# A macaron block on one core: attention, output projection and second feed-forward layer in one block

**Profile.** One profiled execution on the slowest core, in us unless ns is written; L12 is line 12 of the kernel. 1 busy time (PEld: TensorE's weight loads), 2 busy tenths in 40 slices (PEclk: granted clock), 3 DMA queues, 4 the chain that ended last, 5 costly groups with the idle time before them and its releaser, 6 DMA issues. The chain is left out here.

```text
span 1524.3 us, 19531 instructions
## 1 busy us (share of the span) xinstructions
PE 1383.1 (91%) x7017; PEld 886.6 (58%) x7017; DVE 758.0 (50%) x1951; ACT 530.8 (35%) x1003; POOL 277.6 (18%) x305
## 2 busy tenths in 40 slices
PE   4999999999999738999999999983749999999999
PEld 3787788788787512333333333322537878788787
DVE  5433443443441568888888888812342222232212
ACT  3222221121121103777777777781111111111111
POOL 1111141141151310121221211210001111111111
PEclk9999999999999856999999999996879999999999
DMA  5121131021021162233242242208830020020100
GB/s 188 56 71 42 42 87 42 28 68 61 28 64 37 43 99 29 37 53 56 38 70 40 45 64 38 45 10 190 212 130 28 0 84 0 1 83 1 55 1 28
DMA packets 93904, 87.42 MB, mean 57 GB/s; under 512 B 50304, under 2 KB 58496, under 8 KB 93808
## 3 DMA queue, kind: packets, MB, share of 16 engines
q1 hardware_dynamic: 90368, 85.82, 23.2%
q10 hardware_dynamic: 3440, 0.36, 0.2%
HBM read 59.67 MB, written 25.95 MB: 56 GB/s over the span
## 5 line engine op out<-in xcount | busy, mean ns | idle before, releaser
L1499 ACT ACTIVATE probs<-psum 128x512 f32<-128x512 f32 (+1 forms) x608 | 310.0, 580 | 105.6 <-PE psum L1435 99.6
L1420 PE MATMUL psum<-k_stack,q_stack 96*128 96x512 bf16 (+3 forms) x768 | 236.1, 348 | 34.0 <-DMA k_stack<-k_parts 24.4
L1525 DVE CUSTOM_DVE_ANT_0 masked_scores<-psum,mask 128x128 bf16<-128x128 f32 (+3 forms) x512 | 232.5, 484 | 43.8 <-PE psum L1420 39.4
L1435 PE MATMUL psum<-q_stack,k_stack 98*128 98x512 bf16 (+1 forms) x608 | 217.7, 374 | 6.9 <-ACT probs L1499 3.6
L1522 DVE TENSOR_REDUCE rowmax<-psum 128x1 f32<-128x512 f32 x256 | 175.9, 687 | 10.1 <-PE psum L1420 8.8
L1420 PEld LDWEIGHTS psum<-k_stack,q_stack 96*128 96x128 bf16 x768 | 73.0, 99 | 168.8 <-DVE rowmax L1525 84.5
L1451 PE MATMUL psum<-probs,v_ones 128*32 128x512 f32 (+3 forms) x1536 | 163.5, 498 | 0.6 <-POOL probs L1407 0.3
L1407 POOL TENSOR_SCALAR_AFFINE_SELECT probs<-probs 128x512 f32<-128x512 f32 x128 | 81.5, 637 | 398.7 <-ACT probs L1499 398.7
L1197 DVE SCALAR_TENSOR_TENSOR ffn_hid<-ffn_hid,psum 128x512 f32<-128x512 f32 (+1 forms) x44 | 30.2, 686 | 193.0 <-ACT ffn_hid L1159 193.0
L1435 PEld LDWEIGHTS psum<-q_stack,k_stack 98*128 98x128 bf16 x608 | 58.5, 98 | 107.1 <-ACT probs L1499 77.6
L1091 POOL TENSOR_TENSOR ffn_hidL<-ffn_hid,ffn_hidH 128x512 fp32r<-128x512 f32 (+1 forms) x44 | 57.0, 1296 | 319.3 <-ACT ffn_hidH L1165 319.3
(11 more groups left out here) (147 smaller groups left out, 2552.9 us busy)
## 6 DMA issues: line engine op xcount, KB each, us to landing
q_stack<-q_parts SPq DMA_DIRECT2D x96, 128.0 KB, 4.3
q_parts<-parts SPq DMA_DIRECT2D x48, 128.0 KB, 1.8
ffn_x<-L_attn_x SPq DMA_DIRECT2D x4, 1024.0 KB, 5.9
ffn_res<-L_attn_x SPq DMA_DIRECT2D x4, 1024.0 KB, 7.3
x<-ffn_res SPq DMA_DIRECT2D x16, 256.0 KB, 2.0
context<-ctx_out SPq DMA_DIRECT2D x64, 64.0 KB, 2.2
ctx_sb<-context SPq DMA_DIRECT2D x4, 1024.0 KB, 7.3
recip_sb<-recips SPq DMA_DIRECT2D x32, 128.0 KB, 9.0
```

What stands on the lines that cost most here:

```text
L1420: nc.tensor.matmul(psum[:, SM + n % SRING, 0:keys], q[0:SROWS, slot, hh, P * qt:P * qt + P], k[0:SROWS, slot, k0:k0 + keys], start=True, s ...
L1435: nc.tensor.matmul(st_tile(g, n), k[0:MROWS, slot, P * kt:P * kt + P], q[0:MROWS, slot, hh:hh + heads, q0:q0 + w], start=True, stop=True). ...
L1499: nc.scalar.activation(probs[:, u % PROBS, hh:hh + heads, 0:units[u][2]], st_tile(g, a), ACT.Exp, scale=DH ** -0.5).then_inc(st_free, 1)
L1525: nc.vector.tensor_tensor_reduce(out=unused[:, n % SRING, 0:keys], in0=scores, in1=mask[:, BANK - keys:BANK], scale=1.0, scalar=NEG, op0=A ...
```

**Timings so far.**

| | before |
|---|---|
| time, median of 3 (lowest to highest) | 1525.04 us (1522.52 to 1530.24) |
| profiled execution: its time, its span | 1526.26 us, 1524.3 us |
| TensorE busy | 1383.1 us, 91% |
| VectorE busy | 758.0 us, 50% |
| ScalarE busy | 530.8 us, 35% |
| mean granted clock of TensorE | 0.951 |
| moved by DMA | 87.42 MB, mean 57 GB/s |

**Computes.**

```python
x = x + 0.5 * ffn(layernorm(x))        # gate, up: 512 -> 1376, down: 1376 -> 512, each with a rank-16 addition
x = x + attn(layernorm(x))             # 32 query heads, 8 key heads, width 16, RoPE, causal softmax, then @ Wo.T
x = x + 0.5 * ffn(layernorm(x))        # ffn(x) = down(silu(gate(x)) * up(x))
```

**Change tried.**

- Attention, the output projection and the second layer become one block. The function `transposed_weights` and the blocks `output_projection` and `ffn` are gone; the second layer's loop over its chunks is taken over as it was.
- Wo is loaded at the second pair of attention and turned by TensorE ahead of the fourth, in the four PSUM banks of the row maxima.
- Context comes in sixteen pieces (four for each group) of 128 rows and 512 tokens, in a ring of six, with reciprocals in a ring of four. Six of the pieces are scaled and cut in the last two pairs of attention, the others behind them. All products of the projection are issued after the last weighing.
- Context halves and residuals use SBUF that held the merged down weights. The first block stores both halves of these to DRAM in its third group, and they are read back in four pieces when x2 is stored.
- The statistics, transposes and cuts of the second layer's first group are placed among the last two groups of the projection.
- In the first block the statistics of the attention norm come in the same place as the residual, one place earlier; Wq is loaded earlier than Wk and Wv.

```diff
-    def load_weights(self, sp, Wq, Wk, Wv):
-        sp.dma_start(self.nat[0][:], Wq.rearrange("(c p) d -> p c d", p=P)).then_inc(self.w_in, 16)
+    def load_query_weights(self, sp, Wq):
+        sp.dma_start(self.nat[0][:], Wq.rearrange("(c p) d -> p c d", p=P)).then_inc(self.wq_in, 16)
+    def load_key_weights(self, sp, Wk, Wv):
         sp.dma_start(self.nat[1][:, 0, :], Wk).then_inc(self.w_in, 16)
         sp.dma_start(self.nat[1][:, 1, :], Wv).then_inc(self.w_in, 16)
...
             sp.wait_ge(merge.job_low, len(merge.jobs))
+            heads.load_query_weights(sp, Wq)
             sp.wait_ge(norm.xT_ps, 2 * TILES)
-            heads.load_weights(sp, Wq, Wk, Wv)
+            heads.load_key_weights(sp, Wk, Wv)
             for t in range(1, NGROUP + 1):
                 store(t - 1)
+                if t == 2:
+                    for to, whole in zip(down_spill, down_w):
+                        sp.dma_start(to[:, 0:FC - 1, :], whole[:, 0:FC - 1, :].bitcast(F32)).then_inc(spilled, 16)
+                        sp.dma_start(to[0:FH[-1], FC - 1, :], whole[0:FH[-1], FC - 1, :].bitcast(F32)
+                                     ).then_inc(spilled, 16)
                 if t == 1:
...
                 if t and at == 3:
                     for j in range(TILES):
                         residual(t - 1, j)
-                if t and at == 4:
                     for j in range(TILES):
                         norm1.bn_stats(dve, t - 1, j, (y_done, TILES * (t - 1) + j + 1))
                     norm1.aggregate(dve, t - 1)
...
+    CC = E // P
+    PIECES = NGROUP * CC
+    CRING, RRING = 6, 4
+    SPANS_FIRST = NS * 4 + HALF
+    WO_AT = 3
...
+    down_pieces = [(0, 1), (1, 3), (3, 7), (7, FC)]
...
+        def sm_index(g, n):
+            return NS * g + n + (CC if NS * g + n >= SPANS_FIRST else 0)
+        def o_bank(t, j):
+            return {0: j, 1: 4 + j, 2: j, 3: (4, 5, 0, 1)[j]}[t]
+        def o_products(pe, t, c, columns):
+            n = CC * t + c
+            for j in columns:
+                for a, b in PRODUCTS:
+                    last = nc.tensor.matmul(psum[:, o_bank(t, j), :], (c_top, c_cut)[a][:, n % CRING, P * j:P * j + P],
+                                            wo[b][:, c, :], start=c == 0 and (a, b) == (0, 0),
+                                            stop=c == CC - 1 and (a, b) == PRODUCTS[-1])
+            return last
+        def wait_piece(engine, n):
+            t, c = divmod(n, CC)
+            if c == CC - 1:
+                engine.wait_ge(o_ps, TILES * t + TILES)
+            else:
+                engine.wait_ge(piece_ps, n - t + 1)
...
+            def load_piece(n):
+                t, c = divmod(n, CC)
+                b, half = divmod(t, HALVES)
+                columns, heads = slice(GROUP * half, GROUP * half + GROUP), slice(b * HKV + 2 * c, b * HKV + 2 * c + 2)
+                if n >= CRING:
+                    wait_piece(sp, n - CRING)
+                sp.dma_start(c_ring[:, n % CRING, :], context[heads, :, columns].rearrange("g r t -> (g r) t")
+                             ).then_inc(c_in[n % CRING], 16)
+                if n >= RRING:
+                    sp.wait_ge(scaled, n - RRING + 1)
+                sp.dma_start(r_ring[:, n % RRING, :],
+                             recips[heads, :, columns].rearrange("g h t -> (g h) t").unsqueeze(1).broadcast_to(
+                                 [2 * HPG, DH, GROUP])).then_inc(r_in[n % RRING], 16)
+            def load_o_res(t):
+                if t:
+                    sp.wait_ge(o_stored, 16 * TILES * t)
+                else:
+                    sp.wait_ge(wo_ps, CC)
+                sp.dma_start(o_res[:], x1[t].rearrange("(j p) d -> p j d", p=P)).then_inc(o_res_in, 16)
+            def store_o(t):
+                for j in range(TILES):
+                    sp.wait_ge(o_done, TILES * t + j + 1)
+                    sp.dma_start(x2[t, P * j:P * j + P, :], o_res[:, j, :]).then_inc(o_stored, 16)
+            def load_x(t):
+                if t:
+                    sp.wait_ge(norm.xT_ps, TILES * t)
+                else:
+                    sp.wait_ge(probs_free, PROBS + NU * NKV)
+                    sp.wait_ge(o_stored, 16 * TILES)
+                sp.dma_start(x[:], x2[t].rearrange("(j p) d -> p j d", p=P)).then_inc(x_in, 16)
...
+                if g == 1:
+                    sp.dma_start(wo_nat[:], Wo.rearrange("(c p) d -> p c d", p=P)).then_inc(wo_in, 16)
+                if g == NKV - 3:
+                    sp.wait_ge(ctx_stored, 16 * STORES * HKV)
+                    sp.wait_ge(rd_stored, DMA + 16 * HKV)
+                    load_o_res(0)
+                    for n in range(RRING):
+                        load_piece(n)
+                if g == NKV - 1:
+                    for n in range(RRING, 2 * CC):
+                        load_piece(n)
             store(NKV - 1)
+            store_o(0)
+            load_x(0)
+            load_o_res(1)
+            sp.wait_ge(ctx_stored, 16 * STORES * (NKV - 2))
+            sp.wait_ge(rd_stored, DMA + 16 * (NKV - 2))
+            load_piece(8)
+            load_piece(9)
             store_recip(NKV - 1)
+            load_piece(10)
             sp.wait_ge(ctx_stored, 16 * STORES * NKV)
             sp.wait_ge(rd_stored, DMA + 16 * NKV)
+            load_piece(11)
+            load_piece(12)
+            load_piece(13)
+            store_o(1)
+            load_o_res(2)
+            load_piece(14)
+            load_piece(15)
+            load_res(0)
+            store_o(2)
+            load_o_res(3)
+            load_x(1)
+            store_o(3)
+            sp.wait_ge(o_stored, 16 * TILES * NGROUP)
+            for piece, (c0, c1) in enumerate(down_pieces):
+                for to, spilled in zip(down_w, down_spill):
+                    whole = min(c1, FC - 1)
+                    sp.dma_start(to[:, c0:whole, :].bitcast(F32), spilled[:, c0:whole, :]).then_inc(down_in[piece], 16)
+                    if c1 == FC:
+                        sp.dma_start(to[0:FH[-1], FC - 1, :].bitcast(F32), spilled[0:FH[-1], FC - 1, :]
+                                     ).then_inc(down_in[piece], 16)
...
+            def turn_wo(n):
+                if n == 0:
+                    pe.wait_ge(wo_in, 16)
+                pe.wait_ge(sm_free, SPANS_FIRST + n + 1)
+                for c in range(CC):
+                    last = nc.tensor.transpose(psum[:, SM + n, P * c:P * c + P], wo_nat[:, c, P * n:P * n + P], ident32[:])
+                last.then_inc(wo_ps, 1)
+            def project(t, c):
+                n = CC * t + c
+                pe.wait_ge(c_low, n + 1)
+                for j in range(TILES):
+                    if c == 0 and t == 0:
+                        pe.wait_ge(sm_free, SRING + sm_index(NKV - 1, NS - 1) + 1)
+                    elif c == 0 and t == 1:
+                        pe.wait_ge(st_free, RING + st_index(NKV - 1, NF - 1) + 1)
+                        pe.wait_ge(ctx_free, 1 + 2 * NKV)
+                    elif c == 0:
+                        pe.wait_ge(o_done, j + 1)
+                    last = o_products(pe, t, c, (j,))
+                    if c == CC - 1:
+                        last.then_inc(o_ps, 1)
+                if c < CC - 1:
+                    last.then_inc(piece_ps, 1)
...
+                if g == WO_AT:
+                    for n in range(CC):
+                        turn_wo(n)
...
+            for t in (0, 1, 2):
+                for c in range(CC):
+                    project(t, c)
+            def transpose(t, j):
+                pe.wait_ge(norm.low_done, TILES * t + j - 1) if TILES * t + j >= 2 else pe.wait_ge(o_done, 7 + j)
+                norm.transpose(pe, t, j, XT + j % 2)
+            for c in range(CC):
+                pe.wait_ge(c_low, 3 * CC + c + 1)
+                for j in (0, 1):
+                    if c == 0:
+                        pe.wait_ge(o_done, TILES + j + 1)
+                    last = o_products(pe, 3, c, (j,))
+                    if c == CC - 1:
+                        last.then_inc(o_ps, 1)
+                transpose(0, c)
+            for c in range(CC):
+                for j in (2, 3):
+                    if c == 0:
+                        pe.wait_ge(o_done, 2 * TILES + j - 1)
+                    last = o_products(pe, 3, c, (j,))
+                    if c == CC - 1:
+                        last.then_inc(o_ps, 1)
...
+                if t == 0:
+                    for piece, (c0, c1) in enumerate(down_pieces):
+                        if c == c0:
+                            pe.wait_ge(down_in[piece], 64 if c1 == FC else 32)
...
+            def piece_high(n):
+                act.wait_ge(scaled, n + 1)
+                nc.scalar.copy(c_top[:, n % CRING, :], c_ring[:, n % CRING, :]).then_inc(c_high, 1)
...
+                if g == WO_AT:
+                    for n in range(CC):
+                        act.wait_ge(wo_ps, n + 1)
```

(162 more changed lines are left out.)

430 lines of the change are left out of this document (122 added, 308 removed).

**Outcome.** The kernel now needs 3.2% less time.

| | before | after |
|---|---|---|
| time, median (lowest to highest) | 1524.11 us (1522.52 to 1530.24) | 1476.05 us (1474.78 to 1477.42) |
| ratio, 95% interval | | 0.9678 (0.9648 to 0.9707) |
| profiled span | 1524.3 us | 1473.0 us |
| TensorE busy | 1383.1 us, 91% | 1370.3 us, 93% |
| mean granted clock | 0.951 | 0.963 |

The account below looks back on a forecast made before the run. The prediction held that nothing busy bounds the stretch behind attention, where TensorE waits for context, Wo, tokens, and VectorE for reciprocals. Its sum was 1525 - 48 + 5 - 4, about 1478 us; it predicted 1477 us, between 1458 and 1496.

Parts of the forecast that it names:

- Three smaller terms: Attention pays back about 5 us, the first block gains perhaps 4 us, the 379 us of the second layer stay.
- The stretch: 48 us saved: From attention's last weighing to the second layer's first gate product: about 66 us in place of 114.
- the 2 us for the low clock: In the stretch behind attention: 2 us added for projection products issued at the low clock.
- The reason for the waits: Stretch, 17 us: piece 8 queued behind 1 MB transfers (5.5 to 12.7 us each), later pieces passing VectorE and ScalarE.
- Attention: 5 us lost: Inside attention: about 5 us paid back for four Wo turns and six context copies on ScalarE.
- The statistics one place earlier: 4 us gained: First block: the 11.9 us for which the first layer's transposes wait shorten by perhaps 4 us.
- The spilled down weights: nothing: Storing 5.6 MB and reading it back falls where DMA engines are 0.20 and 0.08 busy; counted as nothing.
- The second layer: unchanged: Behind the stretch: 379 us in which TensorE is full, and they stay.

**Why the prediction was right in its sum, and where its terms missed.**

The forecast was 1477 us (its terms add up to 1478), and the kernel takes 1476.05. The direction and the largest term were right. Three smaller terms were too small, two of them gains (8.2 and 5.6 us missed) and one a loss (6.3 us missed), and the stretch behind attention gave 3.1 us less than forecast. Together that is 4 us on the profiled spans (51.3 in place of 47), and 1 us on the medians, which differ by 48.1. So the closeness owes something to errors that cancel.

The main cause of the gain is the stretch between attention's last weighing (probabilities times values) and the second layer's first gate product: 114.7 us before, 69.8 after, 44.9 us of a span that fell by 51.3. The projection's products themselves became no quicker: from the first to the last of them it is 66.5 us before and 69.4 after. What went are the two ends, 27.7 us ahead of the first product and 20.4 us behind the last one, now 0.2 us each. Experiments give 19.5 us of the 44.9 to the six context pieces that are ready when attention ends (with none ahead the stretch took 89.3 us) and 10.1 us to the removed boundary between attention and projection (with the block cut there again it took 79.9 us). The two may overlap. Since attention pays for the pieces, the kernel with none ahead took 1483.42 us, only 7.4 us more: most of the gain in time doesn't need them. What none of the runs separates is the rest: Wo turned inside attention, the boundary ahead of the second layer, and its first tokens normalised among the last products. The traces show that the waits for Wo (14.0 us) and for the tokens (14.1 us) are gone, the latter but for 3.3 us.

- **The stretch: 48 us saved.** It measured 44.9. The forecast left 66 us: 43.7 of products, 3 of token transposes, 17 of waits and 2 for the low clock. The waits measured 17.0 us and the transposes 2.1. Too small were the 2 us for the low clock. Beside products, waits and transposes some 7 us remain, where after waits of 7.9, 2.0, 3.8 and 3.3 us the products ran 0.43 us apart in place of 0.23. "TensorE: Matmul & The Clock Gate" of the Trainium skill, in "Wait — 56ns, not 53.3ns?", gives 426.7 ns from start to start for 512 columns at 1.2 GHz; the trace agrees. For 2.4 GHz it gives 215.7 ns, where this kernel's fp32 products come 227 ns apart; the measurement stands.
- **The reason for the waits: small loads queued behind large ones, and pieces that pass VectorE and ScalarE at 2 us each.** The size of 17 us was right, the reason only in part. With pieces 8 and 9 loaded ahead of the 1 MB transfers the kernel took 1476.24 us, no less: the wait ahead of piece 8 went and others came. "DMA: Bandwidth & Descriptors" of the Trainium skill says in "Queues, rings and completion order" that each DMA engine takes a ring's descriptors in ring order; that run agrees, since with the loads exchanged the wait for the tokens took the place of the wait ahead of piece 8. With the 2 MB of reciprocals of the last eight pieces left out, the kernel took 1467.09 us and the stretch 59.7. The forecast had put nothing on these loads by themselves. The contexts of pieces 8 to 10 land 2.4 and 2.2 us apart with them and 0.7 us without. Nor had it counted that the instruction stream which issues the loads waits in its own order, 8.5 us for the last pair's reciprocals to be stored and 5.6 us for a store ahead of a load of residuals. How the 17 us divide between slow transfers and late issues no run shows.
- **Attention: 5 us lost.** It lost 11.3. The work was counted (Wo's turning, 2.7 us, and the casts), the waiting wasn't. ScalarE stood 6.5 us at the cast of piece 4, which it reached before the piece's load was even issued, with a context copy behind it for which TensorE waited 7.3 us; the granted clock over the ten microseconds there was 0.61, and 1.00 without the wait. With the casts of pieces 4 and 5 moved behind attention, attention took 476.8 us in place of 485.3 and the kernel 1466.15 us.
- **The statistics one place earlier: 4 us gained.** The first block gained 12.2, three times as much, the term that was furthest off. With the statistics put back alone it ended 9.2 us later and the kernel took 1484.15 us. The mechanism was right, but the price of a 2 us wait isn't 2 us: around two of the three the granted clock was 0.83 over ten microseconds, in place of 1.00. A further wait of 1.5 us, for Wv, is gone as well; the forecast left it out, and that the earlier load of Wq removed it wasn't tried.
- **The spilled down weights: nothing.** Right. 5.6 MB were stored within 16.9 us and read back with no wait of TensorE.
- **The second layer: unchanged.** It is 5.6 us shorter in all seven traces with the new block. Of that 2.4 us are its first twelve gate products, which before ran at the lower clock behind a wait of 14.1 us (5.2 us in place of 2.8). The other 3.2 us are products issued closer together, the down products above all (0.228 us apart on average in place of 0.233, over more than 500 of them in each trace). The reason for it wasn't tried.

**What to carry to other kernels.**

Work run ahead inside a stage that is full should be put into an in-order engine only behind the point at which its data is sure to be there. Here the kernel took 1483.42 us with no piece run ahead and 1476.05 us with six, but 1466.15 us when two of the six casts, one of which had to wait for a late load in ScalarE's order, came behind attention.

Before reordering loads, look at what each kind of load gets. A mean rate over a stretch (here 210 to 220 GB/s) holds idle time and slow transfers, and isn't what the queue can do: with 1 MB loads the same queue moved 376 GB/s. Here another order gained nothing, and leaving out one kind of small load gained 10.1 us of the stretch, about twice what its bytes would take at the better rate.

A short repeated wait of TensorE costs its own length and often the clock behind it, so look at the granted clock around it. And when blocks are merged, read the ends of the stretch as well as its middle: here all that the stretch gained lay ahead of the first product and behind the last.

**What the runs showed of the hardware.**

A wait of 2 us could cost more than itself: in the kernel with the statistics put back, TensorE was idle 2.0 of ten microseconds around each of two such waits, and the granted clock over them was 0.83. Around the wait of 7.3 us in attention it was 0.61 over ten microseconds, and 1.00 without that wait.

The rate of the one DMA queue depended on what it moved. The store of the down weights, 20 KB per partition, ran at 409 GB/s over ten microseconds, with a DMA share of 1.00; 1 MB loads of tokens and residuals at 376 GB/s, with 1.04; context pieces with their reciprocals at 189 GB/s, with 0.66. Without reciprocals in between three context loads of 256 KB landed 0.7 us apart, with them 2.4 and 2.2 us.

A boundary between blocks cost TensorE 8.5 us of standing still, stores of the last results included, and 10.1 us in the stretch.
